# Masks of four gathered tiles from one equality and one product, in a graph layer on one core

**Profiler page.** One profiled execution on the slowest core, in us unless ns is written; L12 is line 12 of the kernel. 1 busy time (PEld: TensorE's weight loads), 2 busy tenths in 40 slices (PEclk: granted clock), 3 DMA queues, 4 the chain that ended last, 5 costly groups with the idle time before them and its releaser, 6 DMA issues.

```text
span 1487.2 us, 27769 instructions
## 1 busy us (share of the span) xinstructions
PE 1272.8 (86%) x8452; PEld 803.6 (54%) x8452; DVE 989.7 (67%) x2905; ACT 688.8 (46%) x1415; POOL 855.7 (58%) x845
## 2 busy tenths in 40 slices
PE   4655107789899999999999999999999999979758
PEld 2434104456666666666666666655556656657524
DVE  8979457777775656476757777677885667641056
ACT  5655364524433443344425555467664666400124
POOL 4756566667677666666666666655556555520025
PEclk9766555579999999999999999999999999965558
DMA  5243442246667666766666555655556555588531
GB/s 198 107 163 158 177 176 49 51 132 184 183 184 204 171 170 170 201 168 168 166 170 186 163 159 163 185 148 149 148 144 190 144 151 145 155 225 266 162 108 73
DMA packets 98626, 238.41 MB, mean 160 GB/s; under 512 B 22644, under 2 KB 36291, under 8 KB 96533
## 3 DMA queue, kind: packets, MB, share of 16 engines
q1 hardware_dynamic: 74990, 183.96, 40.5%
q0 software_dynamic: 23488, 52.66, 14.9%
HBM read 203.19 MB, written 33.36 MB: 159 GB/s over the span
## 4 chain that ended last, share of the span: by engine, by line
PE 73%; DVE 8%; DMA 7%; issue 4%; POOL 4%; ACT 2%; DVEq 1%; SPq 0%; ACTq 0%; POOLq 0%
PE ps L1278 35%; PE ps L1263 14%; PE ps L1241 12%; PE ps L1282 7%; PE ps L1244 3%; DMA product_parts<-big 3%; POOL big L576 2%; DMA q<-product_parts 2%; DVE big L912 1%; ACT big L684 1%; DVE big L981 1%; DVE big L1170 1%; DVE big L934 1%; PE ps L1320 1%; DVE big L969 1%
## 5 line engine op out<-in xcount | busy, mean ns | idle before, releaser
L588 POOL DMA_INDIRECT q<-node_table,src_g x734 | 712.1, 970 | 426.9 <-PE ps L1244 277.3
L1278 PE MATMUL ps<-big,q 128*128 128x298 bf16 (+2 forms) x4116 | 642.2, 284 | 13.5 <-DMA q<-product_parts 11.8
L1278 PEld LDWEIGHTS ps<-big,q 128*128 128x128 bf16 x4116 | 338.1, 102 | 138.4 <-DMA q<-product_parts 13.0
L981 DVE TENSOR_TENSOR big<-big,ps 128x490 f32 (+1 forms) x434 | 276.3, 637 | 181.3 <-PE ps L1263 180.1
L715 ACT ACTIVATE hot_b<-off_b,ones 128x512 bf16<-128x512 bf16 x231 | 166.5, 721 | 450.5 <-PE ps L1263 448.9
L989 DVE TENSOR_SCALAR q<-iota_a,q 128x490 bf16<-128x490 f16 (+1 forms) x922 | 288.2, 357 | 54.3 <-PE ps L1263 30.4
L710 ACT ACTIVATE off_b<-iota_b,q 128x128 bf16<-128x128 bf16 x922 | 293.9, 389 | 6.3
L1241 PE MATMUL ps<-mask,q 128*128 128x96 f32 x1468 | 242.0, 291 | 61.6 <-DVE mask L957 61.6
L1263 PE MATMUL ps<-q,hot_b 128*128 128x490 bf16 (+1 forms) x922 | 252.5, 378 | 16.5 <-DVE q L989 9.1
L1241 PEld LDWEIGHTS ps<-mask,q 128*128 128x128 f32 x1468 | 213.7, 206 | 87.2 <-DVE mask L957 78.9
L969 DVE TENSOR_TENSOR big<-big,ps 128x120 f32 x367 | 101.4, 276 | 114.8 <-PE ps L1244 78.5
(11 more groups left out here) (125 smaller groups left out, 679.1 us busy)
## 6 DMA issues: line engine op xcount, KB each, us to landing
q<-product_parts SPq DMA_DIRECT2D x343, 388.0 KB
product_parts<-big SPq DMA_DIRECT2D x12, 1552.0 KB, 5.7
q<-node_table,src_g POOLq DMA_INDIRECT x734, 3.0
node_table<-big SPq DMA_DIRECT2D x12, 280.0 KB, 2.9
own_part<-big SPq DMA_DIRECT2D x12, 256.0 KB, 3.0
big<-own_part SPq DMA_DIRECT2D x3, 1024.0 KB, 9.2
dense_columns<-q SPq DMA_DIRECT2D x5, 596.0 KB
big<-dense_columns SPq DMA_DIRECT2D x5, 596.0 KB, 6.6
```

The source lines that it names most:

```text
L588: pool.indirect_dma_start(out=ring[:, t % R, :], out_offset=None, in_=table, in_offset=bass.IndirectOffsetOnAxis(ap=src_g[:, t:t + 1], axi ...
L981: nc.vector.tensor_tensor(to, to, ps[:, 1 + cg % 2, 0:NT * w].rearrange("p (a w) -> p a w", w=w), ALU.add).then_inc(counts_added, 1)
L1278: last = nc.tensor.matmul(ps[:, 3 + m, 0:n], c[:, P * (MIX * part + m):P * (MIX * part + m + 1)], counts[k % 2][:, a, 0:n], start=(a == 0 ...
```

**Starting point.**

| | before |
|---|---|
| median of 3 runs | 1482.28 us (1480.95 to 1483.71) |
| the profiled execution | 1488.91 us, span 1487.2 us |
| TensorE busy | 1272.8 us (86%) |
| VectorE busy | 989.7 us (67%), 2905 instructions |
| GpSimd busy | 855.7 us (58%) |
| L948 `eq`, 128x48 | x367, 73.2 us, 200 ns each |
| L957 `mask`, 128x192 | x367, 129.5 us, 353 ns each |
| L969 addition of a group | x367, 101.4 us, 276 ns each |
| L989 one-hot tile | x922, 288.2 us, 357 ns each |

**Computes.**

```python
def reference(x, src, dst, W1, b1, WA, WB, W2, b2):    # 6250 nodes, 200000 edges sorted by dst, D = 128, MIX = 4
    h = jnp.maximum(_layernorm(x, axis=-1), 0.0)
    H = gelu(h @ W1.T + b1)
    X_src = H[src]
    W_tar = gelu(X_src @ WA.T) @ WB.T                      # (E, 4)
    cross = X_src[:, :, None] * W_tar[:, None, :]
    agg = gelu(segment_sum(cross, dst, num_nodes))         # (N, 128, 4)
    out_edge = einsum('ehm,em->eh', agg[dst], W_tar)
    cnt = segment_sum(ones, dst)
    agg_node = segment_sum(out_edge, dst) / maximum(cnt, 1)[:, None]
    feat = gelu(concatenate([agg_node, H], axis=1))
    return x + feat @ W2.T + b2
```

**Modification.** One `eq` and one `mask` serve two groups (a quad of four tiles, index `q4`); the last has two tiles. There are two mask buffers and three `eq` buffers of four tiles in place of four of two tiles each. Equality, product and the additions of the two groups before stand at the even group; at an odd group VectorE only loads a register. TensorE still sums group by group. The ring of gathered rows has 20 slots in place of 18. The path for unusual inputs is adapted in the same way and does not run here.

```diff
@@ -49,14 +49,17 @@
 TG = G1 - G0
 NG = TG // G
 NA = N - D0 + W
-R = 18
+R = 20
 ROW = 140
 TP = 2 * (D + MIX)
 NP = 1 + SPL * MIX
 SLOT = PL * W
 EV = MIX + 2
 EV_BANK = [2, 4, 5, 6]
-MB = 4
+Q = 2 * G
+NQ = -(-NG // 2)
+MB = 2
+EB = 3
 HA = 6
 HB = 4
 CROW = 1552
@@ -171,8 +174,8 @@
         base_c = sb("base_c", [1, CGG], i16)
         hot_b = sb("hot_b", [P, 2, HB, P], bf16)
         off_b = sb("off_b", [P, HB, P], bf16)
-        eq = sb("eq", [P, MB, G, W], bf16)
-        mask = sb("mask", [P, MB, G, MIX, W])
+        eq = sb("eq", [P, EB, Q, W], bf16)
+        mask = sb("mask", [P, MB, Q, MIX, W])
         iota_a = sb("iota_a", [P, NT * CW], f16)
         iota_b = sb("iota_b", [P, P], bf16)
         iota = sb("iota", [P, W])
@@ -942,21 +945,24 @@
                 v.load([reg], cell)
                 return v.snap(reg, min_val=0, max_val=largest)
 
-            def make_eq(g):
-                if g >= MB:
-                    v.wait_ge(group_summed, g - MB + 1)
-                nc.vector.tensor_tensor(eq[:, g % MB, :, :], iota[:, None, :].to_broadcast([P, G, W]),
-                                        dloc_g[:, G * g:G * g + G][:, :, None].to_broadcast([P, G, W]),
+            def make_eq(q4):
+                n = min(Q, TG - Q * q4)
+                if q4 >= EB:
+                    v.wait_ge(group_summed, 2 * (q4 - EB + 1))
+                nc.vector.tensor_tensor(eq[:, q4 % EB, 0:n, :], iota[:, None, :].to_broadcast([P, n, W]),
+                                        dloc_g[:, Q * q4:Q * q4 + n][:, :, None].to_broadcast([P, n, W]),
                                         ALU.is_equal).then_inc(eq_ready, 1)
 
-            def make_mask(g):
-                s = G * g % R
-                for t in range(G):
-                    v.wait_ge(gathered[s + t], 16 * (G * g // R + 1))
-                v.wait_ge(eq_ready, g + 1)
-                nc.vector.tensor_tensor(mask[:, g % MB, :, :, :],
-                                        eq[:, g % MB, :, None, :].to_broadcast([P, G, MIX, W]),
-                                        ring[:, s:s + G, D:D + MIX][:, :, :, None].to_broadcast([P, G, MIX, W]),
+            def make_mask(q4):
+                n, s = min(Q, TG - Q * q4), Q * q4 % R
+                for t in range(n):
+                    v.wait_ge(gathered[s + t], 16 * (Q * q4 // R + 1))
+                v.wait_ge(eq_ready, q4 + 1)
+                if q4 >= MB:
+                    v.wait_ge(group_summed, 2 * (q4 - MB + 1))
+                nc.vector.tensor_tensor(mask[:, q4 % MB, 0:n, :, :],
+                                        eq[:, q4 % EB, 0:n, None, :].to_broadcast([P, n, MIX, W]),
+                                        ring[:, s:s + n, D:D + MIX][:, :, :, None].to_broadcast([P, n, MIX, W]),
                                         ALU.mult).then_inc(masks_ready, 1)
 
             def add_group(g):
@@ -1047,13 +1053,14 @@
                         .then_inc(most_ready, 1)
                 for g in slot.gathers:
                     starts_g[g] = column(regs_g[g % 6], base_g[:, g:g + 1], N - D0)
-                    if g + 1 < NG:
-                        make_eq(g + 1)
-                    make_mask(g)
+                    if g % 2 == 0:
+                        if g // 2 + 1 < NQ:
+                            make_eq(g // 2 + 1)
+                        make_mask(g // 2)
+                        for done_g in pending_g:
+                            add_group(done_g)
+                        pending_g = []
                     pending_g.append(g)
-                    if g % 2 == 1 and g >= 3:
-                        add_group(pending_g.pop(0))
-                        add_group(pending_g.pop(0))
                 for k, j in slot.counts:
                     cg = GROUP0[k] + j
                     starts_c[cg] = column(regs_c[cg % 4], base_c[:, cg:cg + 1], WIDE[k])
...
@@ -1236,22 +1243,22 @@
             for g in range(4):
                 nc.tensor.matmul(group_psum(g, 0, SLOT), zero[:, :], zero[:, 0:SLOT], start=True, stop=True)
 
-            def sum_group(o, b, s):
+            def sum_group(o, b, e, t0, s):
                 for t in range(G):
-                    nc.tensor.matmul(o[:, 0:MIX * W], ring[:, s + t, 0:D], mask[:, b, t, :, :],
+                    nc.tensor.matmul(o[:, 0:MIX * W], ring[:, s + t, 0:D], mask[:, b, t0 + t, :, :],
                                      start=(t == 0), stop=(t == G - 1))
                 for t in range(G):
                     last = nc.tensor.matmul(o[0:NP, MIX * W:SLOT], ring_b[:, s + t, TP:TP + NP],
-                                            eq[:, b, t, :], start=(t == 0), stop=(t == G - 1))
+                                            eq[:, e, t0 + t, :], start=(t == 0), stop=(t == G - 1))
                 last.then_inc(group_summed, 1)
 
             for slot in SLOTS:
                 s = slot.stage
                 for g in slot.gathers:
-                    pe.wait_ge(masks_ready, g + 1)
+                    pe.wait_ge(masks_ready, g // 2 + 1)
                     if g >= 4 and g % 2 == 0:
                         pe.wait_ge(added, g - 2)
-                    sum_group(group_psum(g, 0, SLOT), g % MB, G * g % R)
+                    sum_group(group_psum(g, 0, SLOT), g // 2 % MB, g // 2 % EB, G * (g % 2), G * g % R)
                 for k, j in slot.counts:
                     cg = GROUP0[k] + j
                     if cg >= 2:
...
```

More of the change, by code:

```diff
@@ L1117, in _ @@
                                 nc.vector.tensor_tensor(
-                                    eq[:, j % MS, :, :], iota[:, None, :].to_broadcast([P, G, W]),
+                                    eq[:, j % MS // 2, G * (j % MS % 2):G * (j % MS % 2) + G, :], iota[:, None, :].to_broadcast([P, G, W]),
                                     dloc_a[:, bass.ds(U * i + G * j, G)][:, :, None].to_broadcast([P, G, W]),
@@ L1123, in _ @@
                                     v.wait_ge(gathered[s], 16 * n + 16 * len(range(s, TG, R)) + 16)
-                                v.wait_ge(eq_ready, GPS * n + NG + j + 1)
+                                v.wait_ge(eq_ready, GPS * n + NQ + j + 1)
                                 nc.vector.tensor_tensor(
-                                    mask[:, j % MS, :, :, :],
-                                    eq[:, j % MS, :, None, :].to_broadcast([P, G, MIX, W]),
+                                    mask[:, j % MS // 2, G * (j % MS % 2):G * (j % MS % 2) + G, :, :],
+                                    eq[:, j % MS // 2, G * (j % MS % 2):G * (j % MS % 2) + G, None, :].to_broadcast([P, G, MIX, W]),
                                     ring[:, G * j:G * j + G, D:D + MIX][:, :, :, None].to_broadcast([P, G, MIX, W]),
@@ L1289, in step @@
                     for j in range(GPS):
-                        pe.wait_ge(masks_ready, GPS * n + NG + j + 1)
-                        sum_group(ps[:, GBANKS[j % MS], 0:SLOT], j % MS, G * j)
+                        pe.wait_ge(masks_ready, GPS * n + NQ + j + 1)
+                        sum_group(ps[:, GBANKS[j % MS], 0:SLOT], j % MS // 2, j % MS // 2, G * (j % MS % 2), G * j)
                 general_path(pe, step)
```

**After the run.** Change in run time: +1.3%.

| | before | after |
|---|---|---|
| median | 1483.61 us (1480.95 to 1486.61, 8 runs) | 1503.05 us (1499.31 to 1505.61, 7 runs) |
| ratio | | 1.013, 95% interval 1.0115 to 1.0146 |
| the profiled execution | 1488.91 us, span 1487.2 us | 1499.18 us, span 1497.4 us |

The change made the kernel slower by 19.4 us. The two profiled executions differ by less, 10.2 us of span. The dense products are followed by 26 us without a matmul in both.

What follows compares the result with a forecast made beforehand. The prediction took TensorE as the limit from about 310 to 1,300 us and VectorE for waits in the first stage; 1482.3 - 3 + 9.6 - 2 made about 1487 us, 8 times in 10 between 1475 and 1493.

Steps and rivals of the forecast that it cites:

- TensorE bounds the dense stages, so less work for VectorE wins nothing there: From about 310 to 1,300 us TensorE is the limit, busy 169.74 of 170.00 us between 680 and 850; VectorE savings shorten nothing.
- The four-tile product takes 0.55 us: VectorE's mask product: estimated to go from 0.35 us for two tiles to 0.55 us for four.
- The stage without dense products wins about 3 us: First stage of gathers, about 219 to 308 us: every second mask wait goes, the others grow; net gain about 3 us.
- Mixed slots cost 13 x 0.74 = 9.6 us: 13 counting slots with an odd then an even group: VectorE waits for TensorE's sum, columns 0.74 us late; 9.6 us lost.
- slightly more: Stages with four or more products a slot might lose slightly more than the 0.74 us a slot; no size given.
- Relief at VectorE elsewhere returns 1 or 2 us: Outside the first stage's waits and the new waits, less VectorE work returns 1 or 2 us; the sum takes 2.

**Why the prediction had the direction right and the time too small.**

The forecast was slower, 1487 us with a range of 1475 to 1493, 4.7 us above the 1482.28 us measured until then. The measured median is 1503.05 us against 1483.61, 19.4 us more. The main cause is the place of the two additions of a finished pair. They moved from the odd group to the next even one, ahead of the slot's one-hot tiles (the columns that TensorE counts with), and in a slot with an odd and then an even group (a mixed slot) VectorE must wait for TensorE's sum of that same slot. Moving the additions in the kernel before, with its masks of two tiles, took it to 1500.66 us from 1483.25; putting them off in the mixed slots alone took the changed kernel to 1485.49 us; and putting them all back at the odd group, with masks of four tiles kept, gave 1478.01 us.

Up to the first matmul behind the dense products the traces differ by 16.6 us. The forecast added up -3 us for the stage without dense products, 9.6 for the mixed slots and -2 for all the rest; measured were -7.5, 15.0 and 8.8, and a start that is 0.4 us later. Term by term:

- *TensorE bounds the dense stages, so less work for VectorE wins nothing there.* Right. VectorE was relieved of 18.6 us of busy time, and with the additions at the odd group stages 2 to 6 were each within 0.5 us of before although the masks were of four tiles.
- *The four-tile product takes 0.55 us.* Right: 554 ns, against 353 for two tiles; the equality takes 250 ns against 200. The Trainium skill, "VectorE: DVE Perf Modes", section "The TRN2 errata — SBUF-src ops pay a fixed extra latency per instruction", says that VectorE's operations that read SBUF pay a fixed extra cost per instruction, and not one in proportion to their size; this trace agrees, since twice the elements cost 1.57 and 1.25 times as much.
- *The stage without dense products wins about 3 us.* Right in kind, too small: it won 7.5 us. I took up to 0.5 us for a wait that goes and 0.2 to 0.3 us for one that grows. Measured, a slot with an even group became 0.68 us shorter (the next slot's mask is there already) and one with an odd group 0.18 us longer. The win needs both parts of the change together. With masks of two tiles and the additions moved the stage did not change; with masks of four and the additions at the odd group it came out within 1 us of before, as TensorE then waited 0.94 us for the one-hot tile behind the additions.
- *Mixed slots cost 13 x 0.74 = 9.6 us.* The mechanism is right and the term was mis-sized: 12 such slots (the one of stage 6 has no counting) cost 15.0 us. The seven with one group of counts cost 0.84 to 0.89 us each, close to the 0.74 that the forecast worked out from one slot of the trace before. The five with two or three groups of counts cost 9.0 us together, 0.6 to 3.0 each. In all twelve TensorE waits 0.74 to 0.79 us for the first one-hot tile. In these five it waits a second time, 0.38 to 0.59 us, for the one-hot tile of the second group, which stands behind a count addition in VectorE's order: in the dearest slot 0.79 us for the first tile and 0.59 us for this one. The forecast gave such stages only "slightly more". 1.5 us of that slot's 3.0 is a fall of TensorE's clock behind the second wait, for which the forecast had no term.

```profile
811.98 0.59 PE L1270 MATMUL ps<-q,hot_b 128*128 128x490 bf16 x2 [0.79 <-issue]
812.05 0.66 DVE L987 TENSOR_TENSOR big<-big,ps 128x490 f32 x1
812.62 0.69 DVE L995 TENSOR_SCALAR q<-iota_a,q 128x490 bf16<-128x490 f16 x2
...
813.16 0.98 PE L1270 MATMUL ps<-q,hot_b 128*128 128x490 bf16 x2 [0.59 <-DVE big L987]
```

The last row names the count addition (L987), but that was done at 812.71; the one-hot tile (L995) begins only at 812.62.
- *Relief at VectorE elsewhere returns 1 or 2 us.* Wrong, and the largest step that failed: the slots that are neither mixed nor in the stage without dense products lost 8.8 us in all. The first dense stage alone lost 7.2 us of it. It makes two groups of counts in most slots and its dense products are short, so VectorE's order sets the pace there as in the stage before. Stages 4 and 5 lost 1.2 and 1.1 us more, mostly in six slots with an even group and two groups of counts, 0.35 to 0.54 us each. The slots of stage 1 in three variants of the order:

| stage 1, not mixed, against before | us |
|---|---|
| masks of two, additions at the even group | +1.4 |
| masks of four, additions at the even group (the change) | +7.2 |
| masks of four, additions at the odd group | -4.1 |

The timeline of that stage after the change shows VectorE with the product of a pair of groups, both additions and then the one-hot tile in one slot, and TensorE (L1248 sums a group, L1270 counts) waiting three times, for 0.19, 0.39 and 0.40 us:

```profile
364.08 0.61 DVE L963 TENSOR_TENSOR mask<-eq,q 128x384 f32<-128x384 bf16 x1 [0.33 <-DVE eq L952]
...
364.61 0.27 DVE L975 TENSOR_TENSOR big<-big,ps 128x120 f32 x1
...
364.74 0.69 PE L1248 MATMUL ps<-mask,q 128*128 128x96 f32 x4 [0.19 <-DVE mask L963]
365.09 0.28 DVE L975 TENSOR_TENSOR big<-big,ps 128x120 f32 x1 [0.21 <-DVE big L975]
...
365.52 0.32 DVE L995 TENSOR_SCALAR q<-iota_a,q 128x392 bf16<-128x392 f16 x1 [0.16 <-issue]
...
365.95 0.33 PE L1270 MATMUL ps<-q,hot_b 128*128 128x392 bf16 x1 [0.39 <-issue]
...
366.68 0.33 PE L1270 MATMUL ps<-q,hot_b 128*128 128x392 bf16 x1 [0.40 <-DVE q L995]
```

Before, with the additions at the odd group, two slots of this stage took 2.55 and 3.24 us; after, 3.64 and 2.55. The slot without additions runs at TensorE's own pace in both. The other one holds a longer equality and product than before, while the half that left the free slot left slack, where it had cost nothing. What the traces leave open is small: the traces are 16.6 us apart at the first matmul behind the dense products and the medians 19.4 us, a difference within the 52 to 58 us that single executions take from there on. That the slack is the reason for the +7.2 us is read from the timelines; the table shows that it takes both parts of the change.

**What to carry to other kernels.**

Count what an in-order engine does ahead of the piece that the other engine needs next, slot by slot, and not its total: here 366 instructions less came with 19.4 us more. When a merge of two steps moves a third one, look at the third one by itself, above all where the schedule lets it wait for a result of its own slot, since that leaves no lead. Here the merged masks with the additions at their old place took 1478.01 us; the new place of the additions cost 17.4 us with masks of two tiles, and 25.0 us with masks of four.

**What the runs showed of the hardware.**

Behind short waits TensorE's clock can fall, and then they cost more than their length. The dearest mixed slot of the changed kernel, in stage 4, cost 3.0 us. In the kernel before with the additions moved the same slot had the same two waits, 0.79 and 0.59 us, and cost 1.54 us, at a clock of 1.00 throughout. In the changed kernel the granted clock fell to 0.50 (1.2 GHz) at the second wait and came back some microseconds later, with TensorE busy all the while. Its windows (length, busy us of PE, PEld, DVE, ACT, POOL, then the clock, DMA share, GB/s):

```profile
811.00:812.00 1.00, 0.21 (x4) 0.14 (x3) 0.76 (x3) 0.00 (x0) 0.70 (x2) 1.00 0.79 205
812.00:813.00 1.00, 0.57 (x2) 0.14 (x2) 1.00 (x4) 0.33 (x1) 0.94 (x1) 1.00 0.69 227
813.00:814.00 1.00, 0.84 (x3) 0.36 (x3) 1.00 (x4) 0.97 (x3) 0.75 (x1) 0.59 0.40 89
814.00:815.00 1.00, 1.00 (x5) 0.36 (x4) 1.00 (x3) 0.70 (x3) 0.69 (x2) 0.50 0.15 36
815.00:816.00 1.00, 1.00 (x5) 0.36 (x4) 0.76 (x3) 0.00 (x0) 0.44 (x1) 0.50 0.16 36
816.00:817.00 1.00, 1.00 (x8) 0.63 (x6) 0.00 (x0) 0.00 (x0) 0.00 (x0) 0.71 0.32 72
```

With most of the time at 1.2 GHz the slot's dense products took 3.17 us (813.93 to 817.10), where those of the slot before took 2.06 us at 2.4 GHz. That is 1.1 us, and the second group of counts was slowed too; against the 1.54 us that the slot cost without a dip, the dip cost 1.5 us, as much as the waits. The changed kernel's trace has one more, from 407 to 410 us, beginning in the mixed slot of stage 1 that cost 2.2 us. The two runs with the additions at the odd group and with the moved additions in the kernel before have one each, near 360 us, in the first mixed slot of stage 1. The traces of the kernel before, of the one with the ring of 20 and of the one with the additions put off in the mixed slots show none between 315 and 1305 us. The Trainium skill, "TensorE: Matmul & The Clock Gate", section "Part 1: The HAM clock gate (the "warmup" mystery)", says that the clock is set by how busy TensorE has recently been, and gives 1.2 and 2.4 GHz for its idle and its busy state; the windows agree, with TensorE busy 0.21 and 0.57 us in the two ahead of the fall. Why the same two waits brought a dip in one execution and none in the other stays open.
